# A Mamba-2 layer in float32: the sum of squares of a row tile behind the tile's output products

## What was changed

On TensorE the product with ones that sums `red` of tile t moves from ahead of the second half's 12 matmuls to behind them (in the very last tile it stays where it was). On VectorE the first remainder of the next tile is moved ahead of the wait for this sum, and the second one ahead of the reduction of the next tile's squares.

```diff
                 for t in range(TT):
+                    if t + 1 < TT:
+                        rest(g, 2 * t + 2)
                     dve.wait_ge(ss_done, g * TT + (t + 2))
-
                     dve.tensor_scalar(ms[:, t:t + 1], yp[:, 0, SS + t:SS + t + 1], 1.0 / (GB * P), 4 * EPS,
                                       ALU.mult, ALU.add).then_inc(ms_done, 1)
                     if t + 1 < TT:
-                        rest(g, 2 * t + 2)
+                        rest(g, 2 * t + 3)
                         sum_squares(t + 1)
                     dve.wait_ge(out_done, g * TT + (t + 2))
                     dve.wait_ge(inv_done, g * TT + (t + 1))
                     dve.scalar_tensor_tensor(acc[:, t, :], ip[:, t % 2, :], inv[:, t:t + 1], acc[:, t, :],
                                              ALU.mult, ALU.add).then_inc(out_free, 1)
-                    if t + 1 < TT:
-                        rest(g, 2 * t + 3)
                     if not final and t < 2:
...
+            def sum_row(g, t):
+                pe.wait_ge(red_done, g * TT + (t + 2))
+                pe.wait_ge(ms_done, g * TT + (t + 1))
+                pe.matmul(yp[:, 0, SS + t:SS + t + 1], red[:, :], ones[:, 0:1], start=True,
+                          stop=True).then_inc(ss_done, 1)
+
...
-                    if c % 2 == 1:
-                        pe.wait_ge(red_done, g * TT + (t + 2))
-                        pe.wait_ge(ms_done, g * TT + (t + 1))
-                        pe.matmul(yp[:, 0, SS + t:SS + t + 1], red[:, :], ones[:, 0:1], start=True,
-                                  stop=True).then_inc(ss_done, 1)
+                    early = final and t == TT - 1
+                    if c % 2 == 1 and early:
+                        sum_row(g, t)
...
                     last.then_inc(yt_used if c % 2 == 0 else out_done, 1)
+                    if c % 2 == 1 and not early:
+                        sum_row(g, t)
```

## The program it belongs to

```python
zxbcdt = hidden_states @ in_proj_w.T          # (4, 256, 512) -> gate, x, B, C, dt
# causal convolution and silu of x, B, C; state-space scan over 128 heads of 64, in 8 groups
y = y * jax.nn.silu(gate)                     # (4, 256, 8192)
yg = y.reshape(b, l, 8, 1024)                 # 8 groups of 1024 channels
var = jnp.mean(yg * yg, axis=-1, keepdims=True)
y = (yg * jax.lax.rsqrt(var + EPS)).reshape(b, l, DIN) * norm_w
attn = y @ out_proj_w.T                       # 8192 -> 512
x = layernorm(x + attn)
x = layernorm(x + ffn(x))                     # ffn: (x@gate.T * x@up.T) @ down.T, 1376 wide
```

## The kernel as it stood

| | |
|---|---|
| median of 3 runs | 1689.81 us |
| the profiled execution: its time, its span | 1690.41 us, 1688.6 us |
| busy share of the span | TensorE 98%, VectorE 77%, ScalarE 60%, GpSimd 31% |
| chain of work that ended last | TensorE 85%, VectorE 5%, issue 4%, ScalarE 4% |
| output projection's matmuls (L1203), 3 x 512 | 206.8 + 200.0 + 199.9 us busy |
| reduction of the squares (L877), 64 | 127.4 us busy, 1991 ns each |
| sum over the partitions (L1196), weight loads of two neighbouring later tiles | at 477.22 and 483.07 us, so 5.85 us a tile |

### Its profile

How to read it: one execution, slowest core, us unless ns; L and a number is a source line. 1 busy time by engine, 2 the same in 40 slices (tenths; PEclk the granted TensorE clock), 3 DMA queues, 4 the chain that set the end, 5 groups by cost and what they waited for, 6 DMA issues and landing times.

```text
span 1688.6 us, 33239 instructions
## 1 busy us (share of the span) xinstructions
PE 1659.4 (98%) x8672; PEld 1309.9 (78%) x8672; DVE 1305.9 (77%) x2015; ACT 1008.9 (60%) x1990; POOL 530.0 (31%) x460
## 2 busy tenths in 40 slices
PE   8998999999999999999999999999999999899998
PEld 6886777777777777777777777777777777688876
DVE  6876888789878977888788778877887688863334
ACT  6556775577557755775577557755775577432221
POOL 2463442244224422442244224422442243210000
PEclk9999999999999999999999999999999999999999
DMA  4235553155325532553255225522552254022100
GB/s 163 94 119 157 130 132 86 47 133 131 81 48 135 129 79 53 134 130 76 56 131 133 72 59 129 135 69 60 131 134 66 58 130 120 1 75 73 33 19 37
DMA packets 176126, 159.57 MB, mean 94 GB/s; under 512 B 68960, under 2 KB 151136, under 8 KB 175968
## 3 DMA queue, kind: packets, MB, share of 16 engines
q1 hardware_dynamic: 176096, 159.22, 36.5%
HBM read 150.23 MB, written 8.91 MB: 94 GB/s over the span
## 4 chain that ended last, share of the span: by engine, by line
PE 85%; DVE 5%; issue 4%; ACT 4%; DMA 1%; DVEq 0%; POOL 0%; SPq 0%; ACTq 0%; POOLq 0%
PE ip L1049 48%; PE ip L1203 17%; PE yp L1153 9%; PE ip L1260 3%; PE tr L1137 3%; PE yp L1049 3%; DVE xc L724 1%; DVE m_sb L822 1%; PE df L1090 1%; ACT sq L580 1%; DVE yt_lo L835 1%; PE yp L1196 1%; ACT yt_hi L539 1%; ACT df L531 1%; ACT df L529 0%
## 5 line engine op out<-in xcount | busy, mean ns | idle before, releaser
L1049 PE MATMUL ip<-x_hi,w_hi 128*128 128x512 f32 x1264 | 519.6, 411 | 4.1 <-DVE xc L724 2.2
L1049 PE MATMUL ip<-x_hi,w_lo 128*128 128x512 f32 x1264 | 501.0, 396 | 0.0
L1049 PE MATMUL ip<-x_lo,w_hi 128*128 128x512 f32 x1264 | 500.6, 396 | 0.0
L724 DVE SCALAR_TENSOR_TENSOR xc<-ip,prm,xc 128x510 f32<-128x510 f32 (+2 forms) x432 | 317.9, 745 | 31.8 <-ACT xc L456 14.4
L529 ACT ACTIVATE df<-cum_i,neg_cum_j 128x256 f32<-128x256 f32 x512 | 240.7, 470 | 124.8 <-DVE m_sb L822 116.1
L822 DVE SCALAR_TENSOR_TENSOR m_sb<-df,g_sb 128x384 f32<-128x384 f32 x512 | 271.0, 552 | 35.4 <-ACT df L531 26.9
L1049 PEld LDWEIGHTS ip<-x_hi,w_hi 128*128 128x128 f32 x1264 | 238.6, 189 | 64.9 <-issue 10.5
L1049 PEld LDWEIGHTS ip<-x_hi,w_lo 128*128 128x128 f32 x1264 | 238.7, 189 | 58.0
L1049 PEld LDWEIGHTS ip<-x_lo,w_hi 128*128 128x128 f32 x1264 | 239.1, 189 | 49.1
L390 POOL TENSOR_TENSOR work<-work 128x512 f32 (+1 forms) x128 | 187.9, 1488 | 203.0 <-DVE work L829 203.0
L321 POOL TENSOR_TENSOR w_lo<-w_raw,w_hi 128x1024 fp32r<-128x1024 f32 x71 | 156.6, 2205 | 243.7 <-ACT w_hi L435 242.7
(11 more groups left out here) (115 smaller groups left out, 2075.5 us busy)
## 6 DMA issues: line engine op xcount, KB each, us to landing
w_raw<-in_pack SPq DMA_DIRECT2D x64, 514.5 KB, 3.6
wo_raw<-out_pack SPq DMA_DIRECT2D x64, 257.0 KB, 2.7
cum_i<-cum_scratch SPq DMA_DIRECT2D x128, 128.0 KB, 2.4
cum_i<-cum_scratch SPq DMA_DIRECT2D x128, 112.0 KB, 2.4
cum_i<-cum_scratch SPq DMA_DIRECT2D x128, 96.0 KB, 2.3
cum_i<-cum_scratch SPq DMA_DIRECT2D x128, 80.0 KB, 2.2
cum_i<-cum_scratch SPq DMA_DIRECT2D x128, 64.0 KB, 2.3
g_scratch<-work SPq DMA_DIRECT2D x8, 768.0 KB, 3.6
```

Source lines behind the costliest of these rows:

```text
L724: dve.scalar_tensor_tensor(o[:, :, s:], i[:, :, :L - s], prm[:, par, col + 3 - s:col + 4 - s], o[:, :, s:], ALU.mult, ALU.add).then_inc(co ...
L1049: last = pe.matmul(bank, r(w[:, par, at:at + P]), r(x[:, c, q * HALF:(q + 1) * HALF]), start=(n == 0), stop=(n == 3 * KC - 1))
```

## On the chip

New time over old: 1.0067, so slower.

The changed kernel took 1699.09 us (median of 5 runs, 1697.74 to 1700.63), the kernel before, on the same chip, 1686.39 us (1685.95 to 1690.07). The ratio is 1.0067, 95% interval 1.0052 to 1.0081: slower by about 11 us. The profiled execution had a span of 1696.0 us.

What follows compares the result with a forecast made beforehand. TensorE was taken to bound the kernel (98% of the span busy). Added waits of 1.65 us a group, seven times 11.5 us, plus 1 to 2 us once in the last group, gave about +13 us: 1702 us, 80% between 1692 and 1710.

Steps and rivals of the forecast that it cites:

- That the kernel would be slower, and by how much: Whole kernel: slower with chance 0.84, by about 13 us in sum, to 1702 us.
- The two waits: Output projection, groups with scores: TensorE waits about 1.5 us for the third tile's remainder, about 1.0 us after second tile's scores.
- The gain that the change takes away with it: Output projection, second and third row tiles: TensorE's standstill of 0.85 us a group goes away.
- Which part of the change makes the scores late: VectorE: the mean square waits for the sum, moved some 2.8 us later, and holds everything behind it; scores 1.9 us later.
- The times of the chain: VectorE, output projection: mean square about 444.9, remainder 445.2, reduction from 445.8, accumulation 447.75, scores 448.4 us.
- The last group: Last group, without scores: VectorE, nearly full with layer norm, starts each tile about 1 us later; 1 to 2 us once.
- The strongest way to the other side: Exponentials still finish ahead of the cast, only removed waits count: 6 us gained, 1684 us; chance of faster 0.10.

## Looking back

### Why the prediction was right, and where it was not

**The cause.** The change made the kernel slower by 11 us (0.67%) because in each of the seven groups with scores it made VectorE's scores 1.90 us later (9.81 us instead of 7.91 us after the group's first product). VectorE's second remainder of the next tile, which the change put ahead of the reduction of the squares, waits there for ScalarE's cast, and reduction and scores stand behind it. ScalarE's exponentials for the next scores wait for these, the cast of the third tile stands behind the exponentials in ScalarE's order, and TensorE waited for that tile's remainder: 1.50 us, then 0.74 us ahead of the fourth tile. Two runs show the chain from both ends. With the whole change and the scores alone moved ahead of the reduction the kernel took 1682.71 us, and with VectorE's order left as the change has it and ScalarE's exponentials put one tile later, 1682.86 us, against 1686.83 us for the kernel before on the same chip; both waits were gone and every tile took 5.85 us. A group was then 2.36 us shorter than with the change (40.97 instead of 43.33 us from its first to its last sum of squares); seven times that is 16.5 us, and the ratios of the times, 1.0067 and 0.9970, are 16.4 us apart.

**That the kernel would be slower, and by how much** was forecast rightly: 1702 us from 1689.81, so 12.2 us (its terms add up to 13); measured were 12.7 us between the medians, 11.3 us by the ratio, which is what seven groups of 1.51 us and about 0.7 us in the last one add up to. The two waits were put at 1.5 and 1.0 us and measured 1.50 and 0.74.

**The gain that the change takes away with it** had the right size: the 0.85 us a group for which TensorE stood still in the kernel before vanish once nothing else is late. The prediction put them in the second and third tile; they stood in the third and fourth, where TensorE's sums came 6.53 and 6.17 us after the ones ahead of them, and 5.84 us in the second. With the scores moved, the group is 40.97 us long against 41.82 us before. So a group's balance is 2.24 us of new waits less 0.85 us of old, 1.39 us by the brackets, and 1.51 us by the length of the group.

**Which part of the change makes the scores late** is the step that missed. The prediction blamed the moved sum: the mean square waits for it and holds everything behind it. In the changed kernel the mean square ran 6.05 us after the group's first product, and VectorE then stood idle for another 0.43 us until ScalarE's cast, which follows the tile's last product, was done; only then came the second remainder (6.64 us in) and the reduction (7.25 us in). So the wait that ended last was that for the cast, which the prediction does not name, and the second remainder's new place had put it ahead of the scores. Two runs bear this out. With TensorE's sum left between the halves and only VectorE's new order, the mean square came 4.38 us after the first product, and the scores 9.98 us after it, as late as ever. With two buffers for the reduced squares and the reduction moved ahead of mean square and second remainder, the scores were 1.22 us earlier than with the change. They were still 0.68 us later than before it, with a 0.55 us wait for GpSimd's root; but there the mean square stood behind the reduction, 6.63 us in, so this is no measure of the moved sum. No run has the moved sum with VectorE's old order, so whether it would make the scores late by itself stays open.

**The times of the chain** came out better than the reason given for them, and in part by luck. Counted from the group's first product, the forecast had the mean square 6.33 us in and the second remainder right behind it, 6.63 us in. The mean square came 0.28 us earlier than that, and the cast took up the difference: the remainder was 6.64 us in, and the scores 9.81 us in where 9.83 us were forecast.

**The last group** came out at the lower end of what was forecast or below it. Forecast were 1 to 2 us more, once, since a VectorE busy with the layer norm starts each tile about 1 us later. With the change in the last group alone the kernel took 1687.24 us, a ratio of 1.0004 (0.9995 to 1.0014): 0.8 us between the medians, with an interval that reaches from -0.8 to 2.4 us. From the profiles it is about 0.7 us, 50.60 us from the group's first product to its last sum against 49.86 us with the old order there. Nor was it 1 us in each tile: in the profile of the changed kernel TensorE waited 1.70 us twice for a remainder, in the first two tiles, and 0.18 us three times later on, where the kernel before waited once, 3.67 us. With the change in the other seven alone it took 1698.18 us, a ratio of 1.0067, that of the whole change.

**The strongest way to the other side** was that the exponentials still finish ahead of the cast and the time is 1684 us. They did not: ScalarE waited 3.89 us for the scores, ran the exponentials, and cast 11.90 us after the group's first product where it had cast 9.99 us after it. In the two kernels where the cast was in time, the one with the scores ahead of the reduction and the one with the exponentials a tile later, the time was 1683 us, 0.3% or 5 us under the kernel before, where this rival put 6 us. The Trainium skill, PSUM — Partial Sum Buffer, "Engine vs sequencer instructions", says that the queues of ScalarE, VectorE and GpSimd are strictly first in, first out; the trace agrees, since the cast began 11.90 us after the group's first product in the changed kernel, right behind the last exponential, and 9.34 us after it where the scores had been moved ahead.

### What to carry to other kernels

When a product that feeds a chain on other engines is moved by one stage, follow the chain through the in-order engines it passes: what here stood behind the late instruction (1.90 us on VectorE) had nothing to do with the sum, and reached TensorE over a third engine. If an instruction moved forward in an engine's order waits for something that ends later than what it overtakes, it holds everything behind it; half of such a change can be worse than the whole (1728.61 us with VectorE's order alone). The cheap mending is to let the instruction that others wait for overtake the long one that nobody needs soon: moving the four lines with the scores ahead of the reduction turned a loss of 0.67% into a gain of 0.3%.

### What the runs showed of the hardware that was not expected

TensorE's clock falls to half speed for some microseconds in the last group or just ahead of it, in every profile of this study but that of the kernel with two buffers for the reduced squares. In the profile of the changed kernel it fell behind a wait of 2.2 us for VectorE's scores (granted clock 0.50 of full speed from 1446 to 1448 us). With the change in seven groups it fell behind waits of 2.2 and 0.4 us between short products (0.61 from 1448 to 1450 us, then 0.50 to 1455 us), in the kernel before at the end of the wait of 3.67 us for the reduction (0.94 from 1444 to 1446 us, then 0.53 to 1453 us). With two buffers TensorE had waits of 2.2, 0.4 and 1.1 us in the same place, and the clock stayed at 1.00, so these waits alone do not tell where it falls. 0.50 is the lower of the two levels (1.2 GHz), and loads of neighbouring products were then 0.43 us apart (1447.18 to 1447.61 in the kernel before) instead of 0.23 us. The Trainium skill, TensorE: Matmul & The Clock Gate, "Wait — 56ns, not 53.3ns?", gives 426.7 ns between the starts of 512-column matmuls at the low clock, which the trace bears out, and 215.7 ns at the high one, where this trace has about 234 ns, and the trace decides.

What was new is that the cost depends on where the stretch falls. In the profile with the change in seven groups it lay on the last group's first half-tile, ahead of a wait for the reduction, which shrank from 3.67 to 1.57 us and paid for it; in that of the kernel before it lay on the second half-tile, with no wait behind it. The same instructions, from the group's first product to its last sum, took 49.86 us in the first and 52.49 us in the second, 2.6 us more. The runs of the kernel before lie at about 1686 and about 1690 us, and its profiled execution, at 1690.41 us, is a long one. That the place of this stretch makes the difference is an assumption: there is no profile of a short one.
